# Layer 1's quantised feed-forward in two parts: gate, up and Silu in the first eight steps, quantisation and the down product beside the exponentials

**Profile.** The page is one execution under the profiler, slowest core; times in us unless marked ns, Lnnn a source line. Parts: engine busy times, 40 slices in busy tenths (PEclk is TensorE's granted clock), DMA queues, the critical chain, the costliest instruction groups (busy, mean ns, idle before and its releaser), DMA issues.

```text
span 771.7 us, 12239 instructions
## 1 busy us (share of the span) xinstructions
PE 651.5 (84%) x4633; PEld 377.2 (49%) x4633; DVE 561.2 (73%) x888; ACT 443.1 (57%) x719; POOL 316.7 (41%) x224
## 2 busy tenths in 40 slices
PE   3549999998799869999997898866786799999885
PEld 2236677675544436767665444433454433434232
DVE  5898999995264488999995258785899667777311
ACT  3838899895212349999995223433112266767573
POOL 5445666562012176666660224420455222222231
PEclk9869999999899989999999799977798789999789
DMA  6400000000000000000000000344000000000000
GB/s 196 125 1 1 1 1 1 2 1 2 0 1 0 0 1 1 2 2 1 2 1 1 2 0 1 82 122 123 1 0 1 3 1 4 2 4 2 31 14 15
DMA packets 17189, 14.50 MB, mean 19 GB/s; under 512 B 6210, under 2 KB 15212, under 8 KB 17132
## 3 DMA queue, kind: packets, MB, share of 16 engines
q1 hardware_dynamic: 17132, 13.73, 6.3%
HBM read 6.19 MB, written 1.05 MB: 9 GB/s over the span
## 4 chain that ended last, share of the span: by engine, by line
PE 38%; DVE 10%; issue 6%; ACT 4%; SPq 2%; DMA 1%; POOL 1%; ACTq 0%; DVEq 0%; POOLq 0%
PE pE L1408 5%; PE pB L1388 3%; PE pC L1278 3%; DVE nm L991 2%; SPq L325 2%; ACT arena L646 2%; PE pB L1234 2%; PE pE L1317 2%; PE pC L1199 2%; PE pA L1373 1%; PE pA L1210 1%; PE pE L1203 1%; PE pB L1288 1%; PE pE L1259 1%; PE pA L1302 1%
## 5 line engine op out<-in xcount | busy, mean ns | idle before, releaser
L374 POOL TENSOR_TENSOR arena<-arena 128x512 f32<-128x512 f32 x64 | 85.3, 1353 | 116.5 <-DVE arena L898 60.1
L383 POOL TENSOR_TENSOR rn<-ss,mhalf 128x16 f32<-128x16 f32 x32 | 104.7, 3273 | 14.5 <-DVE ss L862 11.5
L646 ACT ACTIVATE arena<-pB 128x512 f32<-128x512 f32 x132 | 63.1, 525 | 31.9 <-PE pB L1388 31.0
L991 DVE TENSOR_REDUCE nm<-pA 128x2 f32<-128x1024 f32 (+2 forms) x82 | 65.2, 816 | 19.1 <-PE pA L1377 18.1
L1278 PEld LDWEIGHTS pC<-arena 128*128 128x128 f32 x512 | 60.3, 192 | 16.4 <-ACT arena L530 16.2
L1278 PE MATMUL pC<-arena 128*128 128x128 f32 x512 | 65.5, 281 | 2.1 <-ACT arena L530 2.0
L1234 PE MATMUL pB<-identf,arena 128*128 128x128 f32 x256 | 38.1, 296 | 23.7 <-DVE arena L898 22.9
L1408 PE MATMUL pE<-arena 128*9 128x256 f32 (+2 forms) x640 | 51.2, 399 | 8.1 <-ACT xs L614 6.6
L526 ACT ACTIVATE arena<-pB 64x512 f32<-64x512 f32 x64 | 37.9, 592 | 31.6 <-PE pB L1234 31.0
L429 POOL TENSOR_SCALAR_AFFINE_SELECT arena<-arena 128x256 f32<-128x256 f32 x32 | 13.0, 407 | 96.7 <-ACT arena L646 71.4
L507 ACT ACTIVATE arena<-pC,b1e_sb 128x512 f32<-128x512 f32 (+1 forms) x24 | 16.4, 683 | 63.1 <-PE pC L1199 63.1
(11 more groups left out here) (231 smaller groups left out, 1529.7 us busy)
## 6 DMA issues: line engine op xcount, KB each, us to landing
arena<-arena SPq DMA_DIRECT2D x48, 128.0 KB, 2.4
arena<-wqkv SPq DMA_DIRECT2D x2, 768.0 KB, 5.4
x_tok<-x SPq DMA_DIRECT2D x4, 256.0 KB, 4.0
out<-lru_out SPq DMA_DIRECT2D x4, 256.0 KB, 2.3
arena<-w SPq DMA_DIRECT2D x2, 341.0 KB
rope_sb<-rope SPq DMA_DIRECT2D x1, 512.0 KB, 4.3
arena<-wo SPq DMA_DIRECT2D x2, 256.0 KB
arena<-nmT SPq DMA_DIRECT2D x24, 8.0 KB
```

The source lines that it names most:

```text
L374: pool.tensor_tensor(ropeA[:, v].rearrange("p (h d) -> p h d", h=HEADS), raw[:, g % 2, v].rearrange("p (h d) -> p h d", h=HEADS), table[:, ...
L383: pool.tensor_tensor(rn[:, g % 2, :], ss[:, g % 2, :], mhalf[:, :], ALU.pow).then_inc(s("rn_done"), 1)
L646: act.activation(slot[:, a, lo:hi], pB[:, a, 0:hi - lo], ACT.Exp).then_inc(s("e_done"), 1)
L991: dve.tensor_reduce(nm[:, b % 2, qt, 2 * r:2 * r + 2], max_pair(k, p)[:, :, lo:hi], AX.X, ALU.max, negate=True).then_inc(s("m_done"), 1)
```

**Old kernel.**

- median of 3 runs: 771.87 us (770.78 to 771.95)
- profiled execution: 773.41 us, span in the trace 771.7 us, granted clock 0.925
- busy over the span: PE, DVE, ACT, POOL: 651.5 (84%), 561.2 (73%), 443.1 (57%), 316.7 (41%) us
- first row maxima of steps 0, 1, 2, 4, 8, 10, 12, 14 start at: 529.5, 536.3, 543.7, 561.3, 598.0, 612.6, 626.5, 633.6 us
- one step's row maxima on DVE: 1.22, 1.28 (two passes), 0.69 us
- hidden product of one tile on DVE: 0.52 us
- quantisation of two tiles on DVE: seven passes: 0.87, 0.19, 0.42, 0.19, 0.89, 0.52, 0.53 us
- its three passes on POOL: 1.43, 1.43, 1.39 us
- sum of two tiles into x_tok on DVE: 0.42 us
- gate and up of one tile on PE, in a stretch at full clock: 0.76 and 0.75 us

**Task.**

```python
def quant(x):                     # last axis in blocks of 16
    scale = maximum(max(abs(xb)) / 6, 1e-12)
    return GRID[searchsorted(MID, abs(xb / scale))] * sign(xb) * scale
xn = layernorm(x)
q, k, v = heads(xn @ Wq.T), heads(xn @ Wk.T), heads(xn @ Wv.T)   # 16 heads of 8
attn = softmax(where(causal, q @ k.T / sqrt(8), -inf)) @ v
h = silu(quant(xn) @ quant(w_gate).T) * (quant(xn) @ quant(w_up).T)   # 352 wide
x = x + attn @ Wo.T + quant(h) @ quant(w_down).T
```

**Patch.** Gate, up, Silu and the hidden product stay in steps 0 to 7, with banks pC and pE in place of pC and pB; all eight units of hidden values (two tiles each) have buffers of their own, in the space of the projections' parts. The row maxima of these steps alternate between pA and pB. Quantisation takes a unit in two steps, from step 8 to 23 on DVE, and on POOL from step 10. One tile a step is transposed behind the last part of the key scores, from step 11 to 26, in free columns of pB, copied by ACT before the exponential there; its down product is formed one step later in free columns of the query scores' last part, and DVE adds it after that part's maxima. The split of the maxima into parts moves from DVE to POOL, their transposes on PE from u = 2 to u = 4 of the step, and their copy on ACT to the next step. The exponentials have five slots instead of six, each 1280 columns wide, and POOL masks them in three passes instead of two.

```diff
-PT_SLOTS = 6
-PT_LOW = 4
-PT_WIDTH = 12 * P
+PT_SLOTS = 5
+PT_WIDTH = 10 * P
...
-ROOMY = UNITS + 1
-PT_AT = (0, 512, 1024, 896)
+QUANT_AT = UNITS
+TILE_AT = QUANT_AT + 3
+PT_AT = (0, 640, 1024, 512)
...
-        q_hid = [arena[:, at:at + UNIT] for at in (hid_at, hid_at + UNIT, hid_at + 2 * UNIT, hid_at + 2560 + 1536)]
-        hqT = arena[:, hid_at + 2560 + 1536 + UNIT:hid_at + 2560 + 1536 + UNIT + 6 * P].rearrange("p (s k t) -> p s k t", s=2, k=3)
+        q_hid = [arena[:, PART_AT + u // 2 * 1536 + u % 2 * UNIT:PART_AT + u // 2 * 1536 + (u % 2 + 1) * UNIT] for u in range(UNITS)]
...
-            return (pA, pC)[(3 * k + p) % 2] if k >= ROOMY else pA
+            return (pA, pC if k >= UNITS else pB)[(3 * k + p) % 2]
...
-            for u in range(UNITS):
+            def quantised_hidden(u):
...
+            def maxima_in_parts(b):
+
+                pool.wait_ge(s("m_done"), 32 * (b + 1))
...
+                src = nm[:, b % 2, :, :]
+                pool.tensor_copy(nm_parts[:, :, 0, :], src).then_inc(s("nm_h"), 1)
+                pool.wait_ge(s("nm_h"), b + 1)
+                pool.tensor_tensor(nm_res[:, :, :], src, nm_parts[:, :, 0, :], ALU.subtract).then_inc(s("nm_r"), 1)
+                pool.wait_ge(s("nm_r"), b + 1)
+                pool.tensor_copy(nm_parts[:, :, 1, :], nm_res[:, :, :]).then_inc(s("nm_m"), 1)
+                pool.wait_ge(s("nm_m"), b + 1)
+                pool.tensor_tensor(nm_parts[:, :, 2, :], nm_res[:, :, :], nm_parts[:, :, 1, :], ALU.subtract).then_inc(s("nm_l"), 1)
+
             zero = pool.to_reg(0.0)
+            maxima_in_parts(0)
...
 
-                slot = pT1[e % PT_SLOTS].rearrange("p a (k c) -> p (a k) c", c=P)
-                pool.wait_ge(s("e_done"), 6 * e + 4)
-                v = slot[:, 7:20:12, :]
-                pool.affine_select(v, v, [[0, 2], [1, P]], ALU.is_ge, zero, base=0, channel_multiplier=-1).then_inc(s("e_masked"), 1)
-                pool.wait_ge(s("e_done"), 6 * e + 6)
-                v = slot[:, 0:24:4, :]
-                pool.affine_select(v, v, [[0, 6], [1, P]], ALU.is_ge, zero, base=0, channel_multiplier=-1).then_inc(s("e_masked"), 1)
+                if e % 2 == 0 and e // 2 < UNITS:
+                    quantised_hidden(e // 2)
+                if e % 8 == 6 and e // 8 + 1 < BATCH:
+                    maxima_in_parts(e // 8 + 1)
+                slot = pT1[:, e % PT_SLOTS, :, :].rearrange("p a (k c) -> p (a k) c", c=P)
+                for need, v in ((4, slot[:, 0:20:5, :]), (4, slot[:, 4:20:10, :]), (6, slot[:, 8:20:10, :])):
+                    pool.wait_ge(s("e_done"), 6 * e + need)
+                    pool.affine_select(v, v, [[0, v.shape[1]], [1, P]], ALU.is_ge, zero, base=0,
+                                       channel_multiplier=-1).then_inc(s("e_masked"), 1)
...
-                if k % 8 == 0 and 1 <= k // 8 <= BATCH:
+
+            def drain_maxima(k):
+                if k % 8 == 1 and 1 <= k // 8 <= BATCH:
...
+            def hidden_copied(t, a):
+
+                if a == 0:
+                    if t >= 2:
+                        act.wait_ge(s("down_ps"), t - 1)
+                    act.activation(hqT[:, t % 2, 0:2, :].rearrange("p k t -> p (k t)"), pB[:, 0, 256:512], ACT.Copy)
+                else:
+                    act.activation(hqT[0:96, t % 2, 2, :], pB[0:96, 1, 256:384], ACT.Copy).then_inc(s("hqT_done"), 1)
...
-                slot = pT1[e % PT_SLOTS]
-                if e == PT_LOW:
-
-                    for b in range(BATCH):
-                        act.wait_ge(s(f"packed{b}"), PACKED)
+                slot = pT1[:, e % PT_SLOTS, :, :]
...
+                for i in range(2) if k < UNITS else ():
+
+                    t = 2 * k + i
+                    act.wait_ge(s("gu_ps"), t + 1)
+                    if t >= 2:
+                        act.wait_ge(s("up_mul"), t - 1)
+                    act.activation(sg[:, i, :], (pC, pE)[i][:, 0, 0:I1], ACT.Silu).then_inc(s("silu_done"), 1)
...
+            def hidden_values(t):
+
+                u = t // 2
+                dve.wait_ge(s(f"packed{u // 2}"), PACKED)
+                dve.wait_ge(s("silu_done"), t + 1)
+                dve.tensor_tensor(q_hid[u][:, (t % 2) * I1:(t % 2 + 1) * I1], (pC, pE)[t % 2][:, 1, 0:I1],
+                                  sg[:, t % 2, :], ALU.mult).then_inc(s("up_mul"), 1)
+
+            def quantise(k, third):
+
+                u, late = divmod(k - QUANT_AT, 2)
+                if 0 <= u < UNITS:
+                    if third == 0 and not late:
+                        dve.wait_ge(s("up_mul"), 2 * u + 2)
+                    for j in ((0,), (1, 2, 3), ())[third] if not late else ((4,), (5,), (6,))[third]:
+                        quant_step("hidden", u, q_hid[u], j)
...
+                    if r == 0 and b >= 2:
+                        dve.wait_ge(s("nm_l"), b - 1)
...
-                        for j in ((0, 1), (), (2, 3, 4), (5, 6))[i] if 1 <= k <= UNITS else ():
-                            quant_step("hidden", k - 1, q_hid[(k - 1) % 4], j)
-                        if i == 0 and 4 <= k < UNITS + 4:
-
-                            u = k - 4
-                            dve.wait_ge(s("down_ps"), 2 * u + 2)
...
-                            v = x_tok[:, 2 * u:2 * u + 2, :].rearrange("p t d -> p (t d)")
-                            dve.tensor_tensor(v, pE[:, 1, 256:512], v, ALU.add).then_inc(s("down_added"), 1)
-                    if r == 7:
-
-                        dve.wait_ge(s("m_done"), 4 * k + 4)
-                        if b >= 1:
...
-                        src = nm[:, b % 2, :, :]
-                        dve.tensor_copy(nm_parts[:, :, 0, :], src).then_inc(s("nm_h"), 1)
-                        dve.wait_ge(s("nm_h"), b + 1)
-                        dve.tensor_tensor(nm_res[:, :, :], src, nm_parts[:, :, 0, :], ALU.subtract).then_inc(s("nm_r"), 1)
-                        dve.wait_ge(s("nm_r"), b + 1)
-                        dve.tensor_copy(nm_parts[:, :, 1, :], nm_res[:, :, :]).then_inc(s("nm_m"), 1)
-                        dve.wait_ge(s("nm_m"), b + 1)
-                        dve.tensor_tensor(nm_parts[:, :, 2, :], nm_res[:, :, :], nm_parts[:, :, 1, :], ALU.subtract).then_inc(s("nm_l"), 1)
...
+                        t = k - TILE_AT - 1
+                        if p == 2 and 0 <= t < TILES:
+
+                            dve.wait_ge(s("down_ps"), t + 1)
+                            dve.tensor_tensor(x_tok[:, t, :], max_pair(k, p)[:, 0, 256:384], x_tok[:, t, :],
+                                              ALU.add).then_inc(s("down_added"), 1)
+                        if i != 1:
+                            quantise(k, p)
+                        if i >= 2 and k < UNITS:
+                            hidden_values(2 * k + i - 2)
...
+                t = k - TILE_AT - 1
                 for qt, lo in (((3, 0),), ((2, 0), (0, 384)), ((1, 0),))[p]:
                     w = (qt + 1) * P
                     for a in range(2):
+                        if p == 2 and a == 1 and 0 <= t < TILES:
+
+                            pe.wait_ge(s("hqT_done"), t + 1)
+                            for j, (o, m) in enumerate(I1_TILES):
+                                mm = pe.matmul(pair[:, 0, 256:384], hqT[0:m, t % 2, j, :], wdT[0:m, j, :], start=False, stop=False)
+                            mm.then_inc(s("down_ps"), 1)
...
+                t = e + LAG - TILE_AT
+                if p == 2 and 0 <= t < TILES:
+
+                    if a == 0:
+                        pe.wait_ge(s("q_out"), QUANTS.index(("hidden", t // 2)) + 1)
+                    for j, at in (((0, 256), (1, 384)), ((2, 256),))[a]:
+                        o, m = I1_TILES[j]
+                        lo = (t % 2) * I1 + o
+                        pe.transpose(bank[0:m, at:at + P], q_hid[t // 2][:, lo:lo + m], identf[:, :])
+                for kt, lo in (((0, 0),), ((3, 0), (1, 128)), ((2, 0),))[p]:
...
-                    pe.wait_ge(s("e_masked"), 4 * h + 4)
+                    pe.wait_ge(s("e_masked"), 6 * h + 6)
...
-                    if b == 0:
-                        pe.wait_ge(s("down_added"), 5)
...
-                        bank = (pC, pB)[t % 2]
+                        bank = (pC, pE)[t % 2]
...
-                    if u in (2, 4) and 3 <= k < UNITS + 3:
-
...
-                        for j, (o, m) in enumerate(I1_TILES):
-                            at = (t % 2) * I1 + o
-                            mm = pe.transpose(pE[0:m, 0, j * P:(j + 1) * P], q_hid[(k - 3) % 4][:, at:at + m], identf[:, :])
-                        mm.then_inc(s("hqT_ps"), 1)
                     if maxima and u % 2 == 0:
                         p = u // 2
-                        if k == ROOMY and p == 0:
+                        if k == UNITS and p == 0:
                             pe.wait_ge(s("up_mul"), TILES)
-                        if k >= ROOMY:
+                        if 3 * k + p >= 2:
                             pe.wait_ge(s("m_done"), 4 * k + (-1, 0, 1)[p])
```

(87 more changed lines are left out.)

7 lines of the change are left out of this document (2 added, 5 removed).

**Estimate beforehand.** It took DVE to bound steps 0 to 7 of the last stage and PE the later ones. Gains of 31 + 2 less 18 and 6 returned made 9 us, hence 763 us, 80% between 750 and 776.

**After the run.** The edit saved 1.5% of the run time.

The changed kernel takes 758.63 us (median of 4 runs, 757.74 to 759.73), the kernel before 771.33 us beside it (767.8 to 771.95): a ratio of 0.9845, 95% interval 0.9811 to 0.9879, so 12.7 us or 1.6% faster.

A forecast was written before the change was run, and what follows sets the result against it.

The forecast's parts named there:

- the first eight steps: Steps 0 to 7: 4.9 us a step, so step 8 starts 39 us after step 0 instead of 69.
- Step 10: Start of step 10: near 581 us where it was 612.6, about 31 us ahead.
- a wait of PE for the transfer of the first maxima: After steps 8 and 9, about 5 us each: PE waits, copy to landed DMA taking 6 us.
- Steps 10 to 13: Steps 10 to 13: about 19 us needed where they took 21, 2 us gained.
- Steps 14 to 26: Moved transposes and down product make these steps some 5.8 us instead of 4.4, returning 18 us.
- the waits for the maxima's transfer: Before steps 18, 26 and 34: the transfer starts later, waits grow 2 us each, 6 in all.
- The feared case: DVE and PE wait for each other: sixteen steps take 6.8 us instead of 5.8, end at 779; slower overall 0.18.

The follow-up runs named there:

- the second part left out: The changed kernel without quantisation of the hidden values, transposes, copies, down products and sums: 734.4 us, ratio 0.9477.

**Why the prediction was right.**

It forecast 763 us, between 750 and 776; measured were 758.6. The direction and the mechanism hold: the time won lies in the first eight steps, and most of it is paid back later, where the moved work meets a full TensorE (PE).

The main cause of the gain: quantisation left the steps that VectorE (DVE) bounded. Steps 0 to 7 fell from 68.5 to 35.5 us. With quantisation alone put back into them the kernel took 786.7 us, 28.0 more than the changed kernel, and these steps 64.2 us. The second part of the cause is the second pair of banks for the row maxima: with that alone undone the kernel took 767.0 us, 8.4 more, and the steps 44.5 us. The main cause of what the gain lost again: the transposes and down products, 1.48 us a step on the chain of waits, where only PE works. Steps 14 to 27 rose from 66.1 to 88.3 us; without quantisation they still took 86.0, and with the transposes and down products left out as well 67.3, so these cost 18.7 us by themselves.

Point by point:

- The first eight steps were forecast at 4.9 us each, 39 in all. They took 35.5: 6.3 the first, 4.05 each of the next six, 4.9 the last. That PE would set their length was right: from 534.5 to 558.7 us it was busy for all of 24.2 us, DVE for 23.2, and the chain of waits holds PE alone. The size was too large. The forecast took 3.0 us a step for gate and up, from durations of 0.76 and 0.75 us in which one group of matmuls still runs while the next has begun; on the chain they take 0.65 or 0.59 us each, 2.42 a step, and the query scores 1.63 instead of 1.8.
- Step 10 was forecast 31 us ahead of its old start; it came 39.3 us ahead (573.25 against 612.56 us). This is the term that was most mis-sized. Besides the 3.5 us above, 1.3 us were there before step 0, which no part of the change explains. The other 3.4 lie in steps 8 and 9, where the forecast added a wait of PE for the transfer of the first maxima. Their split on GpSimd took 1.3 us (562.5 to 563.8 us) where DVE's had taken 4.6 (592.4 to 597.1 us, three of its passes over 128 x 64 numbers at 1.44 to 1.46 us each beside GpSimd's quantisation), the copy could start at 565.8, and steps 8 and 9 took 9.6 us on DVE, just long enough to hide the transfer: PE waited for it, but DVE had no idle time before step 10's first maxima.
- Steps 10 to 13 were forecast 2 us shorter than before, and were 2.6 us longer. Two things were missed. One is DVE. The forecast's own figures, 3.1 us of maxima and 1.8 of quantisation, make 19.6 in four steps even without the sums into x_tok, and DVE was busy for 21.5: five of its passes took 2.7 us longer than alone while GpSimd passes ran (0.50 and 0.61 us for 0.17, twice 0.97 for 0.19, 0.90 for 0.52). In steps 10 and 11 DVE was busy for 10.56 of 10.63 us. The other is the granted clock, 0.58 there, after steps 8 and 9 had left PE busy for 5.5 of 9.6 us. With only the second bank pair undone, the same four steps ran at 0.67 and took 21.8 us, 1.9 less, with DVE busy for 21.6; so of the 4.6 us some 1.9 are the clock, and the rest, by these busy times, is DVE's. What a full clock would give stays open: of two attempts to keep it up with extra matmuls, one held it until 575 us, and it fell behind a wait of PE for a DMA (758.7 us), and in the other it fell earlier (763.4 us).
- Steps 14 to 26 were forecast to return 18 us, at 1.4 us a step (0.83 and 0.49 us for the down product and transposes before, which add up to 1.32), and the waits for the maxima's transfer to grow by 2 us at each of three places. The first term was a little small: 13 steps at 1.48 us, and 0.86 for step 27, make 20.1. The second was wrong in kind. A PE that is busy all the time arrives late at its waits: they came to 2.2 us in these steps, as many as before, and the third wait, before step 34, took 1.4 us where it had taken 1.5. With the second part left out PE is early again, and the waits of these steps are 3.4 us.
- The feared case, DVE and PE holding each other up, did not happen: without any quantisation steps 14 to 27 still took 86.0 us, 2.3 less. But it was near. Without the transposes and down products they took 79.8 us, with DVE busy for 5.27 of 5.30 us in one step. Two engines stood within 0.6 to 0.9 us a step of each other there, so that either half left out alone gave 2.3 or 8.5 us, and both together 21.0.

The errors partly cancelled: 8.3 us more won by step 10, 4.6 more lost in the four steps behind it, and 1.8 less from there on (22.2 where 18 and 6 were forecast). Errors of 8.3 and 4.6 us beside a forecast gain of 9 are large, so that 763 lies within 5 us of the measured 758.6 is in part luck.

**What to carry to other kernels.**

Work that leaves a stage bounded by one engine and goes to a stage bounded by another is worth the difference of the two sums, each taken on the engine that bounds its stage: here 33 us of DVE's passes and bank waits against 1.48 us a step on PE. The gain ends where the next engine of the sending stage begins: here PE, busy for all of 24.2 us, with DVE at 23.2. Take that engine's sum from a chain of waits, since durations that overlap add up to too much (3.0 us for gate and up where the chain has 2.42). Before moving work, also look at the engine that is second in the receiving stage: it tells what undoing the move, or the next improvement, can return at most. A wait is not a fixed price: it shrinks as its engine gets later for other reasons, and comes back (3.1 us of idle PE in one step without the transposes) once that engine is relieved.

**What the hardware showed that was not expected.**

DVE's short passes end with GpSimd's long passes. From the changed kernel's timeline of DVE and POOL, in step 14:

```profile
599.34 1.67 POOL L358 TENSOR_TENSOR arena<-arena 128x704 f32<-128x704 f32 x1
...
600.07 0.99 DVE L762 TENSOR_SCALAR qsc<-qam 128x44 f32<-128x44 f32 x1
...
601.09 0.43 DVE L765 RECIPROCAL qrc<-qsc 128x44 f32<-128x44 f32 x1
601.10 1.39 POOL L418 TENSOR_TENSOR arena<-arena,qsc 128x704 f32<-128x704 f32 x1
...
601.55 0.97 DVE L768 TENSOR_SCALAR qrc<-qrc 128x44 f32<-128x44 f32 x1
```

L762 and L768 handle 128 x 44 numbers and take 0.17 to 0.19 us alone. Here the first starts at 600.07 and ends at 601.06, just after the GpSimd pass that ends at 601.01; the second starts at 601.55 and ends at 602.52, just after one that ends at 602.49. The reciprocal between them keeps its 0.43 us. The Trainium skill, page "SBUF — State Buffer", section "Who interferes with whom", says that a DVE pass in a mode that uses two ports and a GpSimd pass exclude each other for a whole instruction; these rows agree, with 0.8 us for each such pass, though no row shows the mode of a pass. With quantisation back in the first steps the same happened every step (128 x 44 numbers in 1.15 us beside a 1.67 us pass), one reason that they took 8.2 us and not the 7.4 that sums of durations had given.

The slow clock outlasts the light load it follows. In the changed kernel PE was busy for 22.5 of 23.7 us from 573.2 us on, at 0.58 on average, and the granted clock was back at 1.00 (2.4 GHz) only between 592 and 594 us. In the kernel before, too, step 8, behind the gap for the maxima's split, ran at 0.50. The Trainium skill, page "TensorE: Matmul & The Clock Gate", section "What's actually happening", says that the throttled state is the default and that activity releases it. The fall after light steps agrees with that; the 20 us at 0.50 in which PE was nearly full do not follow from it. With extra matmuls behind the transposes of the maxima the difference was larger: PE was busy for 30.9 of 31 us from 569 to 600 us, and the clock was 0.50 throughout. Why, no run here shows.

The two GpSimd additions of a quantisation (128 x 704) took 1.43 us before and 1.67 to 1.69 us after, the multiplication behind them 1.39 in both. Their operands lie elsewhere in memory and they run beside other passes. With quantisation put back into the first steps, beside the maxima and hidden products as before but at the new places in memory, they took 1.67 us again, which speaks for the places; it was not tried by itself.
